# Scaling gathered rows on VectorE, and ScalarE's excess for every pair of steps

## What was changed

VectorE takes over the weights of the gathered rows: for each of the 16 rows one operation multiplies it by its weight and adds it to one of two running sums (even and odd rows), the first two rows are only multiplied, and a last addition joins the two sums. The first eight rows are done one step earlier than the whole fold was, the other eight in the fold's old step. ScalarE no longer scales rows. `selected` is gone: ScalarE now writes the excess in every double step, in two alternating buffers, and TensorE subtracts it in every double step. ScalarE's order in each even step is the excess of this double step, then the exponential of the one before.

```diff
--- before.py
+++ after.py
-        over = sb("over", [P, 2, PER * P], BF16)
+        over = [sb(f"over_{i}", [P, 2, PER * P], BF16) for i in range(2)]
...
-        gathered = [sem(f"gathered_{i}") for i in range(GROUP)]
-        scaled = sem("scaled")
+        gathered = [sem(f"gathered_{i}") for i in range(2)]
+        row_added = sem("row_added")
...
-                    ).then_inc(gathered[h], 16)
+                    ).then_inc(gathered[n % 2], 16)
...
             def key_products(n):
 
-
                 before = n - 1
                 now, old = 0 <= n < TWOS, 0 <= before < TWOS
                 if now and n % NBLK == 0:
                     d = n // NBLK
                     pe.wait_ge(m_read, M_USE["turn", d // GROUP, d % GROUP] + 1)
-                if n % 2 == 0:
-                    if old:
-                        pe.wait_ge(over_ready, before // 2 + 1)
-                        for half in range(2):
-                            pe.matmul(psR[before % RING][:, 512 * half:512 * (half + 1)], nidentb[:], over[:, half, :],
-                                      start=True, stop=False)
-                        first_halves(psR[before % RING], 0, before, False)
-                    if now:
-                        if n >= RING:
-                            pe.wait_ge(w_ready, n // 2)
-                        first_halves(psR[n % RING], 0, n)
-                    if old:
-                        second_halves(psR[before % RING], 0, before)
-                    if now:
-                        second_halves(psR[n % RING], 0, n)
-                else:
-                    if old:
-                        pe.wait_ge(e_ready, before + 1)
-                        first_halves(psR[before % RING], 1, before)
-                    if now:
-                        if n >= RING:
-                            pe.wait_ge(e_ready, n - RING + 1)
-                        first_halves(psR[n % RING], 1, n)
-                    if old:
-                        second_halves(psR[before % RING], 1, before)
-                    if now:
-                        second_halves(psR[n % RING], 1, n)
+                if old:
+                    pe.wait_ge(over_ready, before + 1)
+                    for half in range(2):
+                        pe.matmul(psR[before % RING][:, 512 * half:512 * (half + 1)], nidentb[:], over[before % 2][:, half, :],
+                                  start=True, stop=False)
+                    first_halves(psR[before % RING], 0, before, False)
+                if now:
+                    if n >= RING:
+                        pe.wait_ge(e_ready, n - RING + 1)
+                    first_halves(psR[n % RING], 1, n)
+                if old:
+                    second_halves(psR[before % RING], 0, before)
+                if now:
+                    second_halves(psR[n % RING], 1, n)
...
-                    if beta // 2 % 2 == 0:
-                        pe.wait_ge(w_ready, beta // 4 + 1)
-                    else:
-                        pe.wait_ge(e_ready, beta // 2 + 1)
+                    pe.wait_ge(e_ready, beta // 2 + 1)
...
-                    nc.scalar.activation(over[:].rearrange("p s k -> p (s k)"), psR[n % RING][:], ACT.Relu,
+                    nc.scalar.activation(over[n % 2][:].rearrange("p s k -> p (s k)"), psR[n % RING][:], ACT.Relu,
                                          bias=shift[:], scale=FAR).then_inc(over_ready, 1)
-
-            def scale_rows(t, h, quarter):
-
-                n = GROUP * t + h
-                if quarter == 0:
-                    act.wait_ge(gathered[h], 256 * (t + 1))
-                for k in range(4 * quarter, 4 * quarter + 4):
-                    last = nc.scalar.mul(G[:, h % 2, k, :], G[:, h % 2, k, :], wgt[:, t % 2, h, k:k + 1])
-                if quarter == 3:
-                    last.then_inc(scaled, 1)
...
-                if i % 4 == 0:
+                if i % 2 == 0:
+                    excess(i // 2)
                     exponentials(i // 2 - 1)
-                    exponentials(i // 2)
-                if i % 4 == 2:
-                    excess(i // 2)
...
-                for h in range(GROUP):
-                    scale = part_at(i, range(SUM_AT[h] - 4, SUM_AT[h]))
-                    if scale:
-                        scale_rows(scale[0], h, scale[1])
...
-            def selected(n):
-                if 0 <= n < TWOS:
-                    weights = ew[n % EW][:].rearrange("p s k -> p (s k)")
-                    dve.wait_ge(d_done, 2 * n + 2)
-                    nc.vector.scalar_tensor_tensor(out=weights, in0=psR[n % RING][:], scalar=15.5, in1=weights,
-                                                   op0=ALU.is_le, op1=ALU.mult).then_inc(w_ready, 1)
-
-            def sum_rows(t, h):
+            def sum_rows(t, h, half):
+
                 n = GROUP * t + h
-                dve.wait_ge(scaled, n + 1)
-                if n:
-                    dve.wait_ge(m_read, M_USE["kT", (n - 1) // GROUP, (n - 1) % GROUP] + 1)
-                rows = G[:, h % 2]
-                for half in (8, 4, 2):
-                    link(nc.vector.tensor_tensor(rows[:, 0:half], rows[:, 0:half], rows[:, half:2 * half], ALU.add))
-                nc.vector.tensor_tensor(kvn[0][:], rows[:, 0], rows[:, 1], ALU.add).then_inc(kv_summed, 1)
+                rows = G[:, n % 2]
+                if half == 0:
+                    dve.wait_ge(gathered[n % 2], 256 * (n // 2 + 1))
+                for k in range(8 * half, 8 * half + 8):
+                    w = wgt[:, t % 2, h, k:k + 1]
+                    if k >= 2:
+                        dve.wait_ge(row_added, TOPK * n + k - 1)
+                        nc.vector.scalar_tensor_tensor(out=rows[:, k % 2], in0=rows[:, k], scalar=w, in1=rows[:, k % 2],
+                                                       op0=ALU.mult, op1=ALU.add).then_inc(row_added, 1)
+                    else:
+                        nc.vector.tensor_scalar(rows[:, k], rows[:, k], w, None, ALU.mult).then_inc(row_added, 1)
+                if half == 1:
+                    if n:
+                        dve.wait_ge(m_read, M_USE["kT", (n - 1) // GROUP, (n - 1) % GROUP] + 1)
+                    dve.wait_ge(row_added, TOPK * n + TOPK)
+                    nc.vector.tensor_tensor(kvn[0][:], rows[:, 0], rows[:, 1], ALU.add).then_inc(kv_summed, 1)
...
-                if i % 4 == 2:
-                    selected((i - LAG) // 2)
...
-                for h in range(GROUP):
-                    t = tile_at(i, SUM_AT[h])
-                    if t is not None:
-                        sum_rows(t, h)
+                for half in range(2):
+                    part = part_at(i + 1 - half, SUM_AT)
+                    if part:
+                        sum_rows(*part, half)
```

More of the change, by code:

```diff
@@ L241, in build @@
         e_ready = sem("e_ready")
-        w_ready = sem("w_ready")
         over_ready = sem("over_ready")
```

## What the kernel has to compute

```python
        scores, idx = jax.lax.top_k(sim, PK_TOPK)
        idx0 = idx[0]
        idx1 = idx[1] * NUM_KEYS
        index = (idx0[..., :, None] + idx1[..., None, :]).reshape(b, n, HEADS, PK_TOPK * PK_TOPK)
        score = (scores[0][..., :, None] + scores[1][..., None, :]).reshape(b, n, HEADS, PK_TOPK * PK_TOPK)
        final_scores, pk_idx = jax.lax.top_k(score, FINAL_TOPK)
        final_indices = jnp.take_along_axis(index, pk_idx, axis=-1)
        final_scores = jax.nn.softmax(final_scores, axis=-1)
...
    k = jnp.einsum('bnhk,bnhkd->bnhd', kv_scores, keys_table[ind])
    v = jnp.einsum('bnhk,bnhkd->bnhd', kv_scores, values_table[ind])
    sim = jnp.einsum('bihd,bjhd->bhij', q, k)
```

## The kernel as it stood

| what | value |
|---|---|
| median of 3 runs | 3227.43 us |
| profiled execution, its time | 3244.55 us |
| profiled execution, its span | 3242.7 us |
| TensorE (PE) busy | 2838.6 us (88%) |
| VectorE (DVE) busy | 2514.3 us (78%) |
| ScalarE (ACT) busy | 2233.3 us (69%) |
| GpSimd (POOL) busy | 2168.3 us (67%) |
| VectorE, `selected` (L693), 128x1024, x256 | 313.5 us busy, 1225 ns each |
| VectorE, folds within G (L703), x384 | 300.0 us busy, 781 ns each |
| VectorE, last addition (L704), 128x128, x128 | 37.6 us busy, 294 ns each |
| ScalarE, exponentials (L536), 128x1024, x512 | 495.8 us busy, 1021 ns each |
| ScalarE, excess (L545), 128x1024, x256 | 285.4 us busy, 1115 ns each |

### One profiled run, no edit

The page is one execution under the profiler, slowest core; times in us unless marked ns, Lnnn a source line. Parts: engine busy times, 40 slices in busy tenths (PEclk is TensorE's granted clock), DMA queues, the critical chain, the costliest instruction groups (busy, mean ns, idle before and its releaser), DMA issues.

```text
span 3242.7 us, 61960 instructions
## 1 busy us (share of the span) xinstructions
PE 2838.6 (88%) x20048; PEld 2051.8 (63%) x20304; DVE 2514.3 (78%) x9865; ACT 2233.3 (69%) x5187; POOL 2168.3 (67%) x2053
## 2 busy tenths in 40 slices
PE   5488898999988988999998889989998888899998
PEld 5355666666666666666666566666666665666666
DVE  3988887787888788777687887888877888888733
ACT  1377766677767776767666777777777777777664
POOL 0577776676667777766566777776766777776661
PEclk9699999999999999999999999999999999999888
DMA  4111111111111111111111111111111111111110
GB/s 148 42 54 57 54 44 50 47 55 51 40 49 56 53 56 51 53 39 49 48 49 48 50 54 51 54 56 49 52 41 48 57 55 55 54 44 44 41 44 15
DMA packets 80116, 166.54 MB, mean 51 GB/s; under 512 B 41713, under 2 KB 42162, under 8 KB 79282
## 3 DMA queue, kind: packets, MB, share of 16 engines
q0 software_dynamic: 65536, 134.35, 14.5%
q1 hardware_dynamic: 14258, 28.22, 2.8%
HBM read 161.38 MB, written 1.05 MB: 50 GB/s over the span
## 4 chain that ended last, share of the span: by engine, by line
PE 50%; DVE 21%; ACT 15%; issue 8%; POOL 5%; DMA 1%; DVEq 0%; SPq 0%; ACTq 0%
PE psW L407 14%; PE psS L326 8%; PE psM L337 6%; PE psR L348 5%; POOL G L311 5%; ACT ew L536 5%; DVE G L703 4%; PE psR L354 4%; ACT G L554 3%; DVE big L847 3%; PE psR L369 2%; DVE ew L693 2%; ACT pT L629 2%; PE psS L331 1%; PE psM L510 1%
## 5 line engine op out<-in xcount | busy, mean ns | idle before, releaser
L311 POOL DMA_INDIRECT G<-table,idx x2048 | 2164.6, 1057 | 1016.9 <-issue 624.3
L407 PE MATMUL psW<-tab,ew 128*128 128x128 f32 x8192 | 1139.3, 285 | 0.0
L407 PEld LDWEIGHTS psW<-tab,ew 128*128 128x128 f32 x8192 | 1031.1, 198 | 54.2 <-issue 54.2
L554 ACT ACTIVATE G<-G,wgt 128x128 f32<-128x128 f32 x2048 | 652.7, 396 | 30.6 <-DMA G<-table,idx 28.9
L536 ACT ACTIVATE ew<-psR 128x1024 f32<-128x1024 f32 x512 | 495.8, 1021 | 146.8 <-PE psR L355 130.2
L693 DVE SCALAR_TENSOR_TENSOR ew<-psR,ew 128x1024 f32<-128x1024 f32 x256 | 313.5, 1225 | 277.0 <-PE psR L355 193.1
L914 DVE TENSOR_REDUCE col<-psS 128x1 f32<-128x256 f32 (+7 forms) x288 | 216.9, 753 | 256.3 <-PE psS L327 254.5
L545 ACT ACTIVATE over<-psR,shift 128x1024 bf16<-128x1024 f32 x256 | 285.4, 1115 | 101.0 <-PE psR L355 83.7
L326 PE MATMUL psS<-kT,qT 64*128 64x512 f32 (+3 forms) x768 | 313.7, 517 | 39.2 <-ACT pT L629 30.8
L348 PE MATMUL psR<-turned,sel 64*128 64x512 bf16 x1024 | 325.4, 397 | 15.7 <-DVE ew L693 13.9
L354 PE MATMUL psR<-turned,sel 64*128 64x512 bf16 x1024 | 328.1, 402 | 0.2
(11 more groups left out here) (133 smaller groups left out, 3936.4 us busy)
## 6 DMA issues: line engine op xcount, KB each, us to landing
G<-table,idx POOLq DMA_INDIRECT x2048
xin<-x SPq DMA_DIRECT2D x32, 512.0 KB
tab<-dense SPq DMA_DIRECT2D x4, 2048.0 KB, 10.7
out<-y SPq DMA_DIRECT2D x32, 32.0 KB
tab<-w_tok SPq DMA_DIRECT2D x4, 144.0 KB
iota<-iota_d SPq DMA_DIRECT2D x1, 256.0 KB
iota<-iota_d SPq DMA_DIRECT2D x1, 224.0 KB
kT<-w_pk SPq DMA_DIRECT2D x1, 128.0 KB
```

The source lines that it names most:

```text
L311: pool.indirect_dma_start(G[:, h % 2, k, :], None, table, bass.IndirectOffsetOnAxis(idx[:, t % 2, h, k:k + 1], 0),).then_inc(gathered[h], 16)
L407: last = pe.matmul(psW[:, 0:KV], ew[beta // 2 % EW][:, beta % 2, q * P:(q + 1) * P], tab[k][:, c, :], start=(c == 0), stop=(c == CHUNKS - 1))
L554: last = nc.scalar.mul(G[:, h % 2, k, :], G[:, h % 2, k, :], wgt[:, t % 2, h, k:k + 1])
```

## Expected

TensorE was taken as the bound, its work plus idle time: +113 us of subtraction, -88 us of waits, +50 us of new waits, so +75 us, 3302 us, lowered to 3275 us for smaller waits; range 3170 to 3345 us.

## Timing with the edit

The edit cost 4.0% of the run time.

The changed kernel takes 3363.35 us, the median of 4 runs (3359.94 to 3365.41), beside 3231.43 us for the kernel before in the same comparison (3219.33 to 3268.16). The ratio is 1.0398, 95% interval 1.0336 to 1.046: slower by 132 us, where 3275 us had been forecast, above the range's upper end of 3345 us.

A forecast was written before the change was run, and what follows sets the result against it.

The forecast's parts named there:

- The bound: Whole kernel: TensorE bounds it, busy 2838.6 us of the 3242.7 us span; time is its work plus about 404 us idle.
- The added subtraction: TensorE, between turned weights and next key product: two 128x512 matmuls in 256 more double steps, 0.44 us each, +113 us.
- The waits for the kT copy: TensorE's turn matmuls waiting for ScalarE's kT copy: about 1.15 us less, 64 times, without the scaling, -74 us.
- The 14 us of waits for the selection: TensorE's waits for VectorE's selection: all 14 us go, together with the kT copy waits -88 us.
- ScalarE's later pT copies: ScalarE's pT copy ahead of a score product: up to 1 us later once per tile, +25 us of TensorE idle time.
- The row sum on VectorE: VectorE's sum of gathered rows that TensorE waits for: ends about 0.8 us later per tile, +25 us.
- The allowance for smaller waits: TensorE's other small waits: ScalarE, freed of some 367 us net, should shave them, so 3302 us was lowered to 3275 us.
- The other side: Lighter ScalarE and VectorE remove nearly all TensorE waits for kT, kvn and pT; about 3170 us likely; chance 0.27 faster.
- The rival's limit: Best case for a faster kernel: TensorE has 245 us less idle time against 113 us more work, given as 3115 us.

## Afterwards

### Why the prediction was too low

The forecast took TensorE as the bound and summed its added work and the changes of its waits: 3275 us, above 3231 us, but the kernel takes 3363 us. The direction was right, the size was not. The main cause of what was missed is VectorE's sum of the gathered rows, which now ends too late for TensorE at all four groups of a tile: TensorE's waits for it rose from 77.4 to 201.2 us, where the forecast had 25 us more.

**The bound, right.** TensorE is busy 87% of the span, and its time is work plus waits. From the timelines of both kernels, each matmul group's share of TensorE's time (the time by which it extends the busy time, with the idle time ahead of it) gives:

| what TensorE does | before, us | after, us | difference, us |
|---|---|---|---|
| subtraction through the negative identity | 124.3 | 244.2 | +119.9 |
| transpositions of kvn, with their waits | 129.6 | 251.9 | +122.3 |
| turns of the split scores, with their waits for kT | 172.4 | 99.7 | -72.7 |
| second attention's score products, with waits for pT and sims | 320.8 | 330.8 | +10.0 |
| key products (psR), with waits for the selection | 568.1 | 543.3 | -24.8 |
| table products (psW) | 998.1 | 979.4 | -18.7 |
| all others | 929.4 | 912.2 | -17.2 |
| span | 3242.7 | 3361.5 | +118.8 |

Half of the subtraction matmuls of the kernel before have no record of their own; their time still falls to that row, as idle time ahead of the other half. The spans differ by less than the 132 us of the medians, as the profiled execution of the kernel before (3244.55 us) was one of its longer ones.

**The added subtraction, right.** Forecast +113 us for 256 pairs of 128x512 matmuls at 0.44 us; +120 us in the trace. Without them, all else as in the changed kernel, the time fell by 92 us, while the waits for the sum grew by 17 us. The Trainium skill, page "TensorE: Matmul & The Clock Gate", section "Back-to-back issue gap", gives N / 2.4 + 2.5 ns at full clock for the gap of an isolated matmul, 216 ns for 512 columns; an estimate from it is 0.43 us a pair. The trace agrees: the second matmul of a pair starts 216 ns behind the first (median of 512 pairs). In the mean over the span it is 244.2 us / 1024 = 0.238 us per matmul, with the slow stretches and the switches.

**The waits for the kT copy, right.** Forecast -74 us, as ScalarE no longer scales rows ahead of two of those copies per tile; the wait went from 124.7 to 53.4 us, -71 us. With ScalarE's scaling kept and only the excess and the subtraction added, it was 140.9 us. The 14 us of waits for the selection went as well.

**ScalarE's later pT copies, about right.** Forecast +25 us; the wait for pT rose by 16 us and that for sims, which the forecast hadn't named, by 19 us. The wait for pT was 81.4 us with the excess and the subtraction alone and 36.3 us with the new row sum alone (57.9 us before), so it grows with the excess.

**The row sum on VectorE, wrong, and it decides.** Forecast: the sum ends 0.8 us later once per tile, +25 us. Measured: the waits for VectorE ahead of the transposition rose from 77.4 to 201.2 us, +124 us, 99 us more than forecast. Three things were wrong in this term.

- The place of the first eight rows. The forecast had only half of a group's rows between the last score reduction (the maximum that VectorE takes once TensorE has written the scores) and the end of the sum. In the changed kernel all 16 rows stand there, in each of the 128 sums, because the step in which the first eight are done begins with that reduction. VectorE's stretch from the end of the reduction to the end of the sum grew by 1.8 us at each of the four heads, from between 4.3 and 5.1 us to between 6.1 and 6.9 us, and not by 0.8 us.
- The price of the small operations. They were put at about 450 us in all; they take 555.6 us. One multiply-and-add of a 128x128 row takes 346 ns, and eight in a row 2.19 us, one per 0.263 us, though 128 columns alone are about 134 ns by the two fold sizes of the kernel before ((1227 - 692) ns for 512 more columns). A group has 17 operations instead of 4, so its time grew by 1.8 us, from 2.7 to 4.6 us, for 13% more columns (2176 instead of 1920). The Trainium skill, page "VectorE: DVE Perf Modes", section "The TRN2 errata — SBUF-src ops pay a fixed extra latency per instruction", says that many small tiles pay this fixed part each, and gives (N+151)/0.96 ns for an fp32 addition of two tensors. The trace agrees for the old operations, 1227 ns at 1024 columns and 294 ns at 128, where the formula has 1224 and 291; the new one, which multiplies as well, takes 346 ns.
- Counting one sum of four. The forecast took 62.3 us in 32 waits as one wait per tile, and added to that; 57.0 us of it were at the third sum of a tile. The other sums had slack of less than what was added: by head the waits went from 1.9, 16.5, 57.0 and 2.1 us to 31.9, 56.5, 71.7 and 41.2 us. Two that had cost 2 us each now cost 32 and 41 us.

Runs show this from both sides. With the same work on every engine, but both bursts (the eight rows done in one step) one pipeline step earlier, only half of the rows are behind the reduction, as the forecast had it: the stretch fell to 2.5 to 3.3 us, the wait from 201 to 8 us, and the kernel took 3188.38 us, 175 us less than the changed kernel and 2% less than the kernel before. With only 8 of 16 rows summed in the same places the wait for kvn and hn fell to 22.6 us and the kernel took 3173.42 us. With all 16 rows in the one step of the old fold the waits stayed (201.7 us, 3376.05 us), so splitting the sum over two steps was no remedy. And with the new row sum alone, without any work added to TensorE, the kernel was 2.5% slower than before, with 282 us of waits for the sum.

**The allowance for smaller waits, not borne out as a gain from ScalarE.** The sum had come to 3302 us and was lowered by 27 us because ScalarE is freed. TensorE's waits for ScalarE other than kT, pT and sims did fall, but by 11 us (58 to 47 us), less than the 19 us by which sims rose. What came off besides was TensorE's clock: the granted clock rose from 0.946 to 0.964, and the table and key products got 19 and about 10 us shorter with the same work. The forecast had nothing on the clock, so that this is near the allowance is luck.

**The other side.** The rival's limit was given as 3115 us; by its own terms, 245 us less of idle time and 113 us more work from 3227 us, it is 3095 us.

So the change as built trades waits for ScalarE (-71 us) and for the selection (-14 us) against 120 us of matmuls and 124 us of waits for VectorE. Both costs are real: without the added subtraction, by which pairs outside the best 16 keep their weights, the kernel is within 0.6% of the kernel before (ratio 1.0055), and with the subtraction and the excess added but the old fold and ScalarE's scaling kept it is 4.4% slower. But once ScalarE is rid of the scaling the matmuls alone don't make it slower: with all of them in place and only the sum a step earlier it is 2% faster than before (ratio 0.9804, 0.9718 to 0.989). The late sum is the larger cost, and the one that could have been avoided.

### What to carry to other kernels

When work moves to another engine, size it at each place where a third engine waits for it, not by the busy times: list every consumer per period, with the wait it has now and the slack where it has none, and add the new work to the stretch between the last input and the end. If the end comes too late though the engine has time elsewhere, a cheap remedy to try is to start a step earlier, ahead of that last input; to split the work within the same busy stretch brought nothing here. And 17 small operations in place of 4, most of them larger, cost their fixed part 13 more times.

### What the hardware showed

A wait of TensorE can cost more than itself. In the changed kernel TensorE stood still for 2.63 us, waiting for VectorE's sum, before its transposition at 1569.1 us. Busy time of the engines (PE, PEld, DVE, ACT, POOL, in us, with instructions) in four stretches around it, then the granted clock, the DMA share and GB/s:

```profile
1560.00:1566.00 6.00, 6.00 (x45) 4.13 (x44) 4.53 (x19) 4.15 (x7) 0.07 (x1) 1.00 0.05 14
1566.00:1569.00 3.00, 0.42 (x4) 0.23 (x3) 2.86 (x11) 1.57 (x2) 0.00 (x0) 0.91 0.00 0
1569.00:1572.00 3.00, 2.94 (x15) 2.44 (x15) 2.69 (x11) 1.04 (x4) 2.03 (x2) 0.53 0.08 22
1572.00:1576.00 4.00, 4.00 (x27) 2.33 (x25) 2.83 (x2) 2.34 (x3) 3.37 (x2) 1.00 0.12 33
```

The engine was granted the full clock (2.4 GHz) before the wait and mostly the lower level (1.2 GHz) in the 3 us behind it. The table product there shows what it costs:

```profile
1565.37 1.06 PE L389 MATMUL psW<-tab,ew 128*128 128x128 f32 x8
...
1569.27 1.92 PE L389 MATMUL psW<-tab,ew 128*128 128x128 f32 x8
```

The same eight matmuls took 1.92 us instead of 1.06 us. The clock missing over the span, (1 - granted clock) x span, is 121 us in the changed kernel, 83 us with the rows one step earlier and 73 us with half of the rows, so some 40 to 50 us came back with the waits. The kernel before, with less idle time on TensorE than the changed one (404 us beside 443 us), misses 175 us (0.054 x 3242.7 us). So idle time in all doesn't set the clock, and why it is lower there stays open. The smaller number of subtractions is not enough for it: the changed kernel with only the old half of them has 0.961. The two kernels with VectorE's selection have the lowest clocks, 0.946 before and 0.944 with the new row sum alone, beside 0.955 to 0.977 in the six without it; which of the things that go with the selection does it was not tested.
